# Order of attention's first steps: columns ahead of the q and k weight splits, V's weights behind the first transposition

## The chip, the cores and the metric

The kernel runs on one core of a Trainium2 chip. Its time is device microseconds of one execution, and the figure used for comparison is the median over several runs. A profile is taken of one further execution; its rows give times from the start of its span, which is the time from the first to the last instruction on the core.

## The reference

The input `x` has 8 sequences of 512 tokens with 512 channels, in float32. Two residual sublayers follow one another:

```
x = x + layernorm(attn(layernorm(x)))          # 16 heads of 32, rotary q and k, causal softmax, @ w_o
x = x + layernorm(block(layernorm(x)))
    block:  h = x + attention2(rmsnorm(x))     # latent kv and q, half of each head rotary, causal
            h + moe(rmsnorm(h))                # one shared expert, 7 routed ones, top 2
```

For the change only the first attention's opening matters. With `n = layernorm(x[0])`, it computes `q, k, v = n @ w_qkv`, in three blocks of 512 columns, then turns q and k by the rotary tables and forms each head's scores.

## The kernel before, in words

Attention works through "cores" (one attention of one sequence: the two sublayers' attentions of the 8 sequences give 16) and within each through four groups of four heads, so the first core has the groups 0 to 3. All work of all cores stands in one list of steps, written by `attention_order` (line 251). Each engine runs through that same list and issues only the instructions which that step has for it. The order on every engine's queue is therefore the order of the list, and an engine that waits in one step holds up all its later steps. From group 0's M onward the list is woven by `merged` (line 213) from shares of TensorE's columns; ahead of it the order is written out by hand.

Products keep float32 accuracy by splitting each operand in two: a high part (a copy by ScalarE to a rounded type) and a low part (VectorE subtracts the high part from the operand). Each product is then three matmuls: high by high, high by low, low by high.

The steps of the opening, with their lines:

- `NL` loads the rows of a sequence (line 510) and, the first time, all weights behind them on SP's queue (lines 432 to 445). `LS`, `LR`, `LN` normalise the rows on VectorE and GpSimd.
- `XT k` transposes one block of 128 channels on TensorE (line 1046); ScalarE copies the columns as high part `xh` (line 689) and VectorE makes the low part `xl` (line 913) and frees the bank.
- `WQ k`, eight of them, split one 128x512 tile of q's and k's weights: ScalarE line 680, VectorE line 908. The tiles come in the order of the channel blocks, two to a block. `WV k`, four of them, split V's weights by the same two lines.
- `P n w k` is a quarter (6 matmuls, line 1053) of a projection of group n. On the first core w picks the half of the tokens, and q and k of the group come out side by side, 256 columns. A whole P has 24 matmuls; its quarters 0 and 2 use the channel blocks 0 and 1, its quarters 1 and 3 the blocks 2 and 3. Behind the last quarter VectorE rotates the result (lines 859, 861, 863) and frees the bank; GpSimd adds the rotation's two parts (line 615). So P 0 0 and P 0 1 make the first and second rotation, P 1 0 the third and P 1 1 the fourth.
- `T n w` transposes q (w = 0) or k (w = 1) of a group on TensorE (line 1137), once both of its halves are rotated; ScalarE copies the high part (line 699), VectorE subtracts (line 921). Behind T of k, SP issues 12 transfers that build the group's stacks, three for each head (line 480).
- `S n h part` are the scores of one head in three parts (line 1171) which alternate between two banks; VectorE takes their row maxima (line 939) and frees the bank. `M n` transposes all maxima of a group (line 1182).
- `V c half q` is a quarter (6 matmuls, line 1053) of V; ScalarE copies each half out (line 806).

XT, P, T and V share two banks, `middle`, in the order of the list.

Two semaphores matter. `qkv_in` counts the two weight loads (q and k together, and V), and ScalarE waits for both ahead of its first split (line 789). `weights_low` counts VectorE's splits: TensorE waits for 8 ahead of its first P and for 12 ahead of its first V (lines 1240 to 1243). `turn_in` counts the later loads of V's weights.

Of the kernel before, what the change touches and what calls it, by code (L numbers as in the profile page):

```python
# [26 lines left out]
P = 128  # L27
D = 512
CT = D // P
T = 512  # L30
# [69 lines left out]
def quarters(*step):  # L100
    return [(*step, k) for k in range(4)]
# [149 lines left out]
def attention_order(cores):  # L251

    yield from [("NL", 0), *(("LS", 0, t) for t in range(TT)), ("LR", 0), *(("LN", 0, t) for t in range(TT)),
                *(("WQ", k) for k in range(2 * CT)), *(("XT", 0, k) for k in range(CT)), *quarters("P", 0, 0),
                *quarters("P", 0, 1), ("NL", 1), *(("WV", k) for k in range(CT)),
                *quarters("P", 1, 0), ("T", 0, 0), ("T", 0, 1), *quarters("P", 1, 1)]
    for h in range(GH):
        yield from [("S", 0, h, part) for part in range(3)]
        if h < 2:
            yield from quarters("V", 0, h)  # L260
    yield from [("T", 1, 0), ("T", 1, 1), ("M", 0)]
    groups = NG * cores
    for n in range(groups):
        yield from merged(head_group(n, groups), projections_between(n // NG, n % NG, cores))
    f, n = cores - 1, groups - 1
    yield "O", n
    for t in range(TT):
        yield "I", n, t
    for t in range(TT):
        yield from quarters("Y", f, t)  # L270
    yield "HS", f
# [22 lines left out]
def attention_layers(nc, x, weights, tables, ln1_w, x1_out, xin_kept, h_out, summed, parts_kept, x_slots, blocks):  # L294
# [4 lines left out]
    with ExitStack() as ctx:  # L299
# [37 lines left out]
        probs = [sb(f"probs{j}", [P, GH, T - P * j]) for j in range(TT)]  # L337
# [19 lines left out]
        qkv_in = semaphore("qkv_in")  # L357
# [3 lines left out]
        turn_in = semaphore("turn_in")  # L361
# [62 lines left out]
        with nc.Block() as block:  # L424

            @block.sync
            def _(sp):
# [3 lines left out]
                def load_weights():  # L431
                    sp.dma_start(rope1[:, :, :, :], tables[0]).then_inc(rope_in, 16)
                    columns = w_qkv.rearrange(by_c, p=P)
                    sp.dma_start(raw_qk, columns[:, :, 0:2 * D]).then_inc(qkv_in, 16)
                    sp.dma_start(probs[0][:, :, :], columns[:, :, 2 * D:3 * D]).then_inc(qkv_in, 16)
                    sp.dma_start(wo[:, :, :], w_o.rearrange(by_c, p=P)).then_inc(wo_in, 16)
                    sp.dma_start(rope2[:, :, :, :], tables[1]).then_inc(rest_in, 16)
                    sp.dma_start(ln1w[:, :], ln1_w).then_inc(rest_in, 16)
                    sp.dma_start(rows[:, :, KEYS], rope_k.rearrange(by_c, p=P)).then_inc(rest_in, 16)
                    sp.dma_start(rows[:, :, LATENTS[0]], kv_d.rearrange(by_c, p=P)).then_inc(rest_in, 16)  # L440
                    sp.dma_start(rows[:, :, LATENTS[1]], q_d.rearrange(by_c, p=P)).then_inc(rest_in, 16)
                    sp.dma_start(wku[:, :], k_u).then_inc(rest_in, 16)
                    sp.dma_start(wvu[:, :], v_u).then_inc(rest_in, 16)
                    sp.dma_start(wq2[:, :, 0, :], q_u.rearrange("p (h d) -> p h d", h=NH)).then_inc(rest_in, 16)
                    sp.dma_start(wq2[:, :, 1, :], rope_q.rearrange("p (h d) -> p h d", h=NH)).then_inc(rest_in, 16)
                    sp.wait_ge(consts, N_CONSTS)
# [226 lines left out]
            def _(act):  # L673
# [5 lines left out]
                def split(to, raw):  # L679
                    act.activation(to, raw, ACT.Copy).then_inc(weights_high, 1)  # L680
# [92 lines left out]
                for step, *which in order:  # L773
                    if step == "XT" and which == [2, 0]:
                        act.wait_ge(rest_in, 16 * N_REST)
                    if step == "T":
                        take_high(*which)
                    if step == "O":
                        take_output(*which)
                    if step == "PV" and which[1] == 1 and which[0] < NR * blocks:  # L780
                        clear(which[0])
                    if step == "ST":
                        exps(*which)
                    if step == "M":
                        take_negmax(*which)
                    if step == "WQ":
                        k, = which
                        if k == 0:
                            act.wait_ge(qkv_in, 16 * 2)
                        mine = slice(k % 2 * D, k % 2 * D + D)  # L790
                        split(wqk[:, 0, k // 2, mine], raw_qk[:, k // 2, mine])
                    if step == "WV":
                        k, = which
                        split(wturn[:, 0, k, :], probs[0][:, k, :])
                    if step == "WS":
                        k, = which
                        if k == 0:
                            act.wait_ge(rest_in, 16 * N_REST)
                        split(second_high[:, k, :], rows[:, k, :])
                    if step == "V" and which[2] == 3:  # L800
                        c, part, _ = which
                        half, pair = divmod(part, 2)
                        if c > 0 and pair == 0:
                            act.wait_ge(pv_done, TT * (NG * (c - 1) + 2 * half + 2))
                        act.wait_ge(*middle.full(("V", c, part)))
                        act.activation(v[:, 2 * pair:2 * pair + 2, half * 2 * P:(half + 1) * 2 * P],
                                       middle.bank(("V", c, part)).rearrange("p (t k) -> p t k", t=2), ACT.Copy)\
                           .then_inc(middle.release(("V", c, part)), 1)
                    if step == "Y" and which[2] == 3 and core_of(which[0])[1] == 0:
                        f, t, _ = which  # L810
                        if t == 0:
                            act.wait_ge(*middle.full(("XT", f + 1, CT - 1)))
                        copy(("Y", f, t), normed[:, t, :])
                    if step == "KU" and which[1] == 3:
                        plain_keys(which[0])
                    if step == "YN":
                        norm_y(*which)
                    if step == "XR":
                        rms_rows(*which)
                    if step == "XI":  # L820
                        norm_rows(*which)
                    if step == "XT":
                        columns(*which)
                    if step == "LAT" and which[2] == 3:
                        p, m, _ = which
                        copy(("LAT", p, m), latT[:, m, :])
# [204 lines left out]
            def _(pe):  # L1031
# [26 lines left out]

                def turned_in(p):
                    if p >= 2:  # L1060
                        pe.wait_ge(turn_in, 16 * (p // 2))

                def latents(p, m, c):

# [172 lines left out]

                pe.wait_ge(consts, N_CONSTS)
                for step, *which in order:
                    if step == "P" and which == [0, 0, 0]:  # L1240
                        pe.wait_ge(weights_low, 2 * CT)
                    if step == "V" and which == [0, 0, 0]:
                        pe.wait_ge(weights_low, 3 * CT)
                    if step == "P" and which == [2 * NG, 0, 0]:
                        pe.wait_ge(rest_in, 16 * N_REST)
                    if step == "XT":
                        columns(*which)
                    if step == "LAT":
                        latents(*which)
                    if step == "P":  # L1250
                        project(*which)
                    if step == "KR":
                        rotated_keys(*which)
                    if step == "KU":
                        plain_keys(*which)
                    if step == "T":
                        transpose_group(*which)
                    if step == "V":
                        values(*which)
                    if step == "S":  # L1260
                        scores(*which)
                    if step == "M":
                        transpose_max(*which)
                    if step == "ST":
                        scores_less_max(*which)
                    if step == "PV":
                        times_v(*which)
                    if step == "SM":
                        sums(*which)
                    if step == "Y":  # L1270
                        output(*which)
# [1125 lines left out]
```

## Time and profile before

| what | value |
|---|---|
| median of 3 runs | 2364.48 us (2362.02 to 2365.16) |
| profiled execution's own time | 2375.47 us |
| its span | 2373.6 us |
| mean granted TensorE clock | 0.953 |
| TensorE busy | 2125.7 us, 90% |
| VectorE busy | 1549.9 us, 65% |
| ScalarE busy | 1068.3 us, 45% |
| GpSimd busy | 1066.9 us, 45% |

A busy share is a mean over the whole span. In a timeline row the first number is the start, the second the duration of the instruction or of the run of like instructions that the row merges, and the bracket at its end gives the idle time of the engine ahead of it and what ended it. PE is TensorE, DVE is VectorE, ACT is ScalarE, POOL is GpSimd, SP is the engine that issues most transfers. L908 is line 908 of the kernel.

### The profile page before, as it was taken

To read this page: it belongs to the slowest core of one execution; us is meant where nothing else is said; L and a number is where in the kernel's file an instruction comes from. 1 tells how busy PE (TensorE), PEld (TensorE's weight loads), DVE (VectorE), ACT (ScalarE), POOL (GpSimd) and SP (SyncE) were. 2 spreads that over 40 slices of the span, in tenths; PEclk is the share of its full clock that TensorE was granted. 3 is DMA by queue.
4 is the path that set the end of the run, shared out by engine and by line. 5 is a ranking of instruction groups with operands and counts; after the bars stand their busy time and mean duration, and the time that the engine had idled before them with its cause. 6 is when DMAs were issued, how large, how long until landed. Compare 5 with 4: busy or idle time off the path is not lost. (4 is left out here: it accounts for less than half of the span.)

```text
span 2373.6 us, 38332 instructions
## 1 busy us (share of the span) xinstructions
PE 2125.7 (90%) x12880; PEld 1516.8 (64%) x12880; DVE 1549.9 (65%) x4272; ACT 1068.3 (45%) x2166; POOL 1066.9 (45%) x1092
## 2 busy tenths in 40 slices
PE   5799989999989999998999999898597999999993
PEld 4576565766756667665666766553365788888872
DVE  5676767677666776666777676774475555665557
ACT  2345454434554433445443355542332455555543
POOL 1445654455564444645545455543255133333322
PEclk9999999999999999998999999997799999999997
DMA  5554456544555645554656455342566788877896
GB/s 165 161 135 143 143 160 206 152 143 116 167 155 172 177 135 153 152 150 126 179 164 183 126 154 141 108 124 56 204 223 236 228 209 211 195 194 188 216 270 222
DMA packets 226527, 400.00 MB, mean 169 GB/s; under 512 B 25118, under 2 KB 95646, under 8 KB 222238
## 3 DMA queue, kind: packets, MB, share of 16 engines
q1 hardware_dynamic: 162590, 297.86, 42.6%
q0 software_dynamic: 17792, 39.99, 8.7%
q10 hardware_dynamic: 45952, 59.71, 7.0%
q8 instruction: 105, 1.72, 0.3%
q14 instruction: 88, 0.72, 0.1%
HBM read 147.85 MB, written 148.44 MB: 125 GB/s over the span
## 5 line engine op out<-in xcount | busy, mean ns | idle before, releaser
L939 DVE CUSTOM_DVE_ANT_0 unused<-score,mask 128x128 bf16<-128x128 f32 (+3 forms) x1024 | 467.8, 486 | 275.4 <-PE score L1171 255.3
L725 ACT ACTIVATE probs<-scoresT 128x512 f32<-128x512 f32 (+3 forms) x1024 | 426.8, 437 | 463.5 <-PE scoresT L1194 449.0
L1194 PE MATMUL scoresT<-stacks 97*128 97x256 f32 (+2 forms) x1024 | 402.1, 408 | 35.4 <-ACT probs L725 26.8
L639 POOL TENSOR_TENSOR probs<-probs 128x1536 f32<-128x1536 f32 (+1 forms) x128 | 374.9, 2929 | 38.4 <-PE out_ps L1208 29.3
L1171 PE MATMUL score<-stacks 96*128 96x256 f32 (+2 forms) x1024 | 350.6, 387 | 29.8 <-DVE rowmax L939 28.1
L628 POOL TENSOR_SCALAR_AFFINE_SELECT probs<-probs 128x512 f32<-128x512 f32 x256 | 163.8, 640 | 368.0 <-ACT probs L725 367.8
L1194 PEld LDWEIGHTS scoresT<-stacks 97*128 97x128 f32 x1024 | 196.6, 195 | 163.3 <-ACT probs L725 96.4
L1171 PEld LDWEIGHTS score<-stacks 96*128 96x128 f32 x1024 | 185.1, 197 | 166.0 <-issue 125.1
L1836 POOL DMA_INDIRECT h_summed<-y,goal x88 | 141.4, 1607 | 294.2 <-ACT y L1932 274.1
L1233 PE MATMUL middle<-wo,outT 128*128 128x512 f32 x512 | 259.5, 597 | 0.0
L956 DVE RECIPROCAL total<-sum_ps 128x128 f32<-128x128 f32 x256 | 235.1, 938 | 36.3 <-PE sum_ps L1219 31.8
L1208 PE MATMUL out_ps<-probs,V 128*32 128x512 f32 (+3 forms) x2048 | 202.7, 469 | 10.9 <-POOL probs L628 10.8
L2246 PE MATMUL into<-xh,wh 128*128 128x512 f32 x480 | 199.1, 415 | 12.9 <-DVE wl L1986 7.6
L1053 PE MATMUL middle<-wqk,xh 128*128 128x256 f32 x1024 | 195.8, 285 | 2.9 <-DVE xl L913 1.6
L2246 PE MATMUL into<-xl,wh 128*128 128x512 f32 x480 | 191.8, 399 | 0.0
L2246 PE MATMUL into<-xh,wl 128*128 128x512 f32 x480 | 191.2, 398 | 0.0
L1053 PEld LDWEIGHTS middle<-wqk,xh 128*128 128x128 f32 x1024 | 167.5, 193 | 8.5 <-issue 5.0
L2148 DVE SCALAR_TENSOR_TENSOR acts<-acts,into 128x512 f32<-128x512 f32 x60 | 41.3, 688 | 184.1 <-issue 93.4
L615 POOL TENSOR_TENSOR qk<-qk,turned 128x512 f32<-128x512 f32 x64 | 82.8, 1294 | 158.2 <-DVE turned L863 158.2
L1053 PE MATMUL middle<-wturn,xh 128*128 128x256 f32 x768 | 146.0, 286 | 0.0
L699 ACT ACTIVATE parts<-middle 128x512 fp32r<-128x512 f32 x128 | 74.6, 597 | 158.3 <-PE middle L1137 156.6
L1053 PE MATMUL middle<-wqk,xl 128*128 128x256 f32 x512 | 144.8, 283 | 0.0
(196 smaller groups left out, 4046.7 us busy)
## 6 DMA issues: line engine op xcount, KB each, us to landing
stacks<-parts SPq DMA_DIRECT2D x768, 128.0 KB, 2.4
x_slots<-mask ACTq DMA_DIRECT2D x56, 1032.0 KB, 5.2
xr<-x_slots SPq DMA_DIRECT2D x22, 1032.0 KB
wturn<-parts_kept SPq DMA_DIRECT2D x7, 2048.0 KB, 8.6
raw<-in_gates SPq DMA_DIRECT2D x24, 512.0 KB
raw<-in_ups SPq DMA_DIRECT2D x24, 512.0 KB
raw<-in_downs SPq DMA_DIRECT2D x24, 512.0 KB
normed<-in_L_attn_x SPq DMA_DIRECT2D x8, 1024.0 KB, 6.2
```

Source lines behind the costliest of these rows:

```text
L628: pool.affine_select(out=diagonal, in_=diagonal, compare_op=ALU.is_ge, fill=0.0, base=0, pattern=[[0, GH], [1, P]], channel_multiplier=-1)\
L639: pool.tensor_tensor(probs[0][:, :, P * j:T], probs[0][:, :, P * j:T], probs[j][:, :, :], ALU.add)\
L725: act.activation(probs[j][:, h, 0:width], scoresT[:, u % ST_BANKS, first:first + width], ACT.Exp, scale=SCALE).then_inc(exp_done, 1)
L939: ins = dve.tensor_tensor_reduce(unused[t][:, :], score.bank(name)[:, first:first + width], mask[:, T - width:T], 1.0, MASKED, ALU.add, AL ...
L956: dve.reciprocal(total[:, mine], sum_ps[:, mine]).then_inc(inverted, 1)
L1053: ins = pe.matmul(to, left[a], right[b], start=(first and n == 0), stop=(last and n == 2))
L1171: ins = pe.matmul(score.bank(name)[:, first:first + width], heads[0:ROWMAX, 0, h, t * P:(t + 1) * P], heads[0:ROWMAX, 1, h, 0:width], star ...
L1194: pe.matmul(scoresT[:, u % ST_BANKS, 0:T - first], heads[0:ROWMAX + 1, 1, h, j * P:(j + 1) * P], heads[0:ROWMAX + 1, 0, h, first:T], start ...
L1208: ins = pe.matmul(out_ps[h * HD:(h + 1) * HD, P * j:T], v[:, j, head:head + HD], probs[j][:, h, :], start=(j == 0), stop=(j == TT - 1))
L1233: ins = pe.matmul(middle.bank(name), tile_of(outT, (NG * f + c) % OUTS, t), wo[:, c, :], start=(c == 0), stop=(c == CT - 1))
L1836: pool.indirect_dma_start(out=summed, out_offset=bass.IndirectOffsetOnAxis(ap=goal[:, k % XR, t:t + 1], axis=0), in_=y[:, k % GIVEN, t, :] ...
L2246: ins = pe.matmul(to, left, right, start=(first and n == 0), stop=(last and n == len(pairs) - 1))
```

## The change

The four XT steps now come ahead of the eight WQ. The four WV steps move from ahead of P 1 0 to behind T 0 1. The eight quarters of V, which stood in two blocks of four behind the scores of heads 0 and 1, now stand one by one behind parts 0 and 1 of each of the four heads. V's weights are counted on `turn_in` and no longer on `qkv_in`, so that WQ waits for q's and k's load alone, WV for V's, and each later wait on `turn_in` counts one load more. TensorE's first quarter of P waits for 4 low weight tiles, and its second for 8.

```diff
-                *(("WQ", k) for k in range(2 * CT)), *(("XT", 0, k) for k in range(CT)), *quarters("P", 0, 0),
-                *quarters("P", 0, 1), ("NL", 1), *(("WV", k) for k in range(CT)),
-                *quarters("P", 1, 0), ("T", 0, 0), ("T", 0, 1), *quarters("P", 1, 1)]
+                *(("XT", 0, k) for k in range(CT)), *(("WQ", k) for k in range(2 * CT)), *quarters("P", 0, 0),
+                *quarters("P", 0, 1), ("NL", 1), *quarters("P", 1, 0), ("T", 0, 0), ("T", 0, 1),
+                *(("WV", k) for k in range(CT)), *quarters("P", 1, 1)]
+    values = quarters("V", 0, 0) + quarters("V", 0, 1)
     for h in range(GH):
-        yield from [("S", 0, h, part) for part in range(3)]
-        if h < 2:
-            yield from quarters("V", 0, h)
+        for part in range(3):
+            yield "S", 0, h, part
+            if part < 2:
+                yield values.pop(0)
...
-                    sp.dma_start(probs[0][:, :, :], columns[:, :, 2 * D:3 * D]).then_inc(qkv_in, 16)
+                    sp.dma_start(probs[0][:, :, :], columns[:, :, 2 * D:3 * D]).then_inc(turn_in, 16)
...
-                            act.wait_ge(qkv_in, 16 * 2)
+                            act.wait_ge(qkv_in, 16)
...
                     if step == "WV":
                         k, = which
+                        if k == 0:
+                            act.wait_ge(turn_in, 16)
...
-                        pe.wait_ge(turn_in, 16 * (p // 2))
+                        pe.wait_ge(turn_in, 16 * (p // 2 + 1))
...
-                    if step == "P" and which == [0, 0, 0]:
-                        pe.wait_ge(weights_low, 2 * CT)
+                    if step == "P" and which in ([0, 0, 0], [0, 0, 1]):
+                        pe.wait_ge(weights_low, CT * (which[2] + 1))
```

## Rows read from the trace of the kernel before

**Rows 1.** The page's first section: busy time, share and instructions of each engine.

```profile
PE 2125.7 (90%) x12880; PEld 1516.8 (64%) x12880; DVE 1549.9 (65%) x4272; ACT 1068.3 (45%) x2166; POOL 1066.9 (45%) x1092
```

**Rows 2.** Windows: stretch, length, each engine's busy us (instructions), granted clock, DMA share, GB/s.

```profile
25.90:31.30 5.40, 5.38 (x25) 5.40 (x26) 0.00 (x0) 1.07 (x3) 0.00 (x0) 1.00 0.48 182
32.00:37.00 5.00, 5.00 (x46) 5.00 (x44) 3.16 (x8) 0.00 (x0) 2.26 (x2) 1.00 0.00 0
42.00:46.00 4.00, 4.00 (x23) 4.00 (x23) 0.69 (x1) 0.27 (x1) 0.29 (x1) 0.57 0.34 76
46.00:49.00 3.00, 1.39 (x9) 0.88 (x7) 2.39 (x8) 0.00 (x0) 1.09 (x1) 1.00 0.88 204
49.00:53.00 4.00, 4.00 (x22) 4.00 (x21) 0.78 (x4) 0.00 (x0) 0.19 (x1) 0.57 0.73 167
55.00:61.00 6.00, 5.01 (x34) 3.92 (x34) 3.59 (x16) 0.60 (x1) 0.00 (x0) 1.00 0.00 0
62.00:78.00 16.00, 13.64 (x95) 10.43 (x94) 8.43 (x25) 8.53 (x20) 6.82 (x5) 1.00 0.51 128
```

**Rows 3.** Timeline of 13 to 26 us: the transpositions, columns and weight splits.

```profile
13.54 1.94 PE L1046 MATMUL middle<-ident,normed 128*128 128x128 f32 x8 [13.54 <-DVE normed L847]
...
14.78 1.28 ACT L680 ACT_TABLE_LOAD   x1 [14.78 <-DMA probs<-in_L_attn_w_qkv]
16.07 4.27 ACT L680 ACTIVATE wqk<-qk 128x512 fp32r<-128x512 f32 x8
16.74 4.91 DVE L908 TENSOR_TENSOR wqk<-qk,wqk 128x512 fp32r<-128x512 f32 x8 [3.34 <-ACT wqk L680]
...
21.56 1.28 DVE L913 SCALAR_TENSOR_TENSOR xl<-middle,xh 128x512 fp32r<-128x512 f32 x2
...
22.30 1.97 PE L1046 MATMUL middle<-ident,normed 128*128 128x128 f32 x8 [6.81 <-DVE xl L913]
23.45 0.60 ACT L689 ACTIVATE xh<-middle 128x512 fp32r<-128x512 f32 x1 [2.14 <-PE middle L1046]
24.08 0.69 DVE L913 SCALAR_TENSOR_TENSOR xl<-middle,xh 128x512 fp32r<-128x512 f32 x1 [1.24 <-ACT xh L689]
...
24.93 0.69 DVE L913 SCALAR_TENSOR_TENSOR xl<-middle,xh 128x512 fp32r<-128x512 f32 x1 [0.16 <-ACT xh L689]
...
25.91 0.76 PE L1053 MATMUL middle<-wqk,xh 128*128 128x256 f32 x2 [1.65 <-DVE xl L913]
```

**Rows 4.** Timeline of 36 to 43 us: V's splits, the third rotation, T of k.

```profile
36.03 1.82 POOL L615 TENSOR_TENSOR qk<-qk,turned 128x512 f32<-128x512 f32 x1 [1.76 <-DVE turned L863]
36.03 3.57 DVE L908 TENSOR_TENSOR wturn<-probs,wturn 128x512 fp32r<-128x512 f32 x4
...
36.94 0.28 PE L1053 MATMUL middle<-wqk,xl 128*128 128x256 f32 x1
...
39.53 0.68 DVE L859 TENSOR_TENSOR qk<-middle,rope 128x512 f32<-128x512 f32 x1
...
40.98 0.66 PE L1137 MATMUL middle<-ident,qk 128*128 128x128 f32 x4 [2.35 <-DVEq L890]
...
42.30 0.69 DVE L921 TENSOR_TENSOR parts<-middle,parts 128x512 fp32r<-128x512 f32 x1 [0.60 <-ACT parts L699]
```

**Rows 5.** Timeline of 43 to 62 us: stacks, first scores and maxima, M.

```profile
43.08 7.85 SPq L480 DMA_DIRECT2D stacks<-parts  x12
...
46.90 0.68 PE L1171 MATMUL score<-stacks 96*128 96x256 f32 x3 [0.53 <-DMA stacks<-parts]
...
47.96 0.29 DVE L939 CUSTOM_DVE_ANT_0 unused<-score,mask 128x128 bf16<-128x128 f32 x1 [0.20 <-DVE turned L863]
...
59.85 0.28 DVE L939 CUSTOM_DVE_ANT_0 unused<-score,mask 128x128 bf16<-128x128 f32 x1
...
61.69 0.08 DVE L939 DVE_READ_ACCUMULATOR2_ANT rowmax<- 128x1 f32 x1
61.92 0.27 PE L1182 MATMUL score<-ident,rowmax 128*16 128x128 f32 x1
```

## The prediction

> **What bounds the kernel now.** I read the page's busy shares first: TensorE is busy 2125.7 us, 90% of the 2373.6 us span [rows 1], and after the first group of heads the engines repeat one order whose steps start from each other, not from a clock time. The change touches only what is issued ahead of the transposition of group 0's maxima (I call it M), at 61.92 us [rows 5]. So the question is how much earlier M starts; what follows keeps its order. The window table comes second, for TensorE's two speeds: 25 matmuls of 256 columns in 5.40 us from 25.9 (0.216 us each) and 46 in 5.00 us from 32 (0.109 us each) [rows 2]. The first is the lower level of 1.2 GHz, although the clock column still prints 1.00 there; in the stretches from 42 and from 49 the column itself prints a mean of 0.57, which is about 3.4 us of 4.0 at 0.50.
>
> The timelines come third, and they show three stalls in the opening. First, ScalarE waits until 14.78 for V's weights, loads its table, splits eight weight tiles, and only then takes the first two banks of columns, so TensorE idles 6.81 us before its second pair of transpositions; the reader should see that VectorE's last operation ahead of the first projection ends at 25.62 (24.93 + 0.69) and the first matmul starts at 25.91 [rows 3]. Second, VectorE's four splits of V's weights (36.03, 3.57 us) stand between the second and third rotation: the third starts at 39.53, although its matmuls had ended at 37.22 (36.94 + 0.28), and TensorE waits 2.35 us for the bank [rows 4]. Third, the scores of the four heads alternate with V's matmuls in large pieces: from the first scores at 46.90 to M pass 15.02 us, while one head's maxima take 1.92 us back to back (59.85 to 61.77) [rows 5].
>
> **Front: columns ahead of the weight splits.** Rebuilt from the lags in [rows 3]: transposition at 13.54; ScalarE 1.15 us behind (22.30 to 23.45), 14.69; the table load, which comes with the first activation, 1.28, to 15.97; VectorE 0.63 behind (23.45 to 24.08), 16.60; the second pair of transpositions 0.74 behind (21.56 to 22.30), 17.34; its low columns 1.78 behind (22.30 to 24.08), 19.12, and 0.85 later (24.08 to 24.93), 19.97; the splits from 20.66. Eight take 4.91 us, so VectorE ends at 25.57, against 25.62 before. ScalarE's eight start about 19.9 at 0.53 us each (4.27 / 8) and stay ahead. VectorE does the same twelve operations and ends when it ended; what is new is that the first 6 of the first 24 matmuls wait for four splits only (23.12) and are done in that time, and 18 wait for all eight. At the lower level the six are 6 x 0.216 = 1.30 us. But the clock rose between 31.3 and 32 after nearly 6 us of matmuls, and if it rises then again, the six are in effect taken from the fast stretch: 6 x 0.109 = 0.65 us. Bounds: 0 (they start early and nothing behind gains) and 2.4 us (1.30, plus a rise some 2 us earlier, of which half is saved). I take 0.65, since the unbroken run starts at the same moment as before.
>
> **Middle: V's weights behind the first transposition.** The third rotation follows its matmuls' end at 37.22 by some 0.1 us (none to the 0.29 between 25.62 and 25.91), 37.32 and not 39.53: 2.2 us, bounds 1.9 and 2.3. With the front, T of k starts at 40.98 - 2.2 - 0.65 = 38.13. T of q comes before it: GpSimd's addition ends at 37.85, or earlier without V's splits beside it [rows 4]. The splits are not gone. ScalarE's four queue behind its second T copy, where its next task is a V copy. VectorE's four queue behind its second T subtraction, which ends at 42.30 + 0.69 - 2.85 = 40.14; they take 2.46 us at 0.614 each or 3.57 as measured, to 42.6 or 43.7, and the fourth rotation (1.45, from 39.53 to the freed bank at 40.98) and the first maximum wait behind them: ready at 44.1 or 45.2. Meanwhile the stacks are issued from 43.08 - 2.85 = 40.23; the first scores follow them by 3.82 us, at 44.05, and the first maximum by another 1.06, at 45.11 [rows 5]. So the stack transfers hide the splits to within 0.1 us; without that cover they cost up to 3.57 us. TensorE's first quarter of V needs them by about 44.5, within the cover. The renamed semaphore adds one load to each later threshold and delays nothing.
>
> **Scores with V's quarters between them.** Per head VectorE needs 1.92 us, the three stack transfers are issued every 1.96 us (7.85 / 4) [rows 5], and TensorE has 12 V matmuls and 1408 score columns (5.5 times 256): 17.5 x 0.109 = 1.91 us at the higher level, 17.5 x 0.216 = 3.8 at the lower. All three pace alike at the higher level; the two score banks make them wait a little for each other, and I take 2.1 us a head. With 1.06 to the first maximum and 0.15 to M (61.77 to 61.92) that is 1.06 + 4 x 2.1 + 0.15 = 9.6 us in place of 15.02: a gain of 5.4. At the lower level throughout it is 4 x 3.8 + 0.5 = 15.7, a loss of 0.7. These are the bounds, and the clock decides between them. The last projection ends about 41.4 (38.13, 0.66 for T of k, 24 x 0.109), and TensorE then waits some 2.6 us for the stacks. Before, 46 to 49 with 1.39 of 3.00 us busy stood ahead of the low stretch from 49 [rows 2]. I therefore count one low stretch of 3.4 us: 0.9 head is done in it and not 1.6, so 0.7 x 2.1 = 1.5 us are lost. Gain 3.9.
>
> **Sum.** 0.65 + 2.2 + 3.9 = 6.75, so 6.7 us. The profiled execution took 2375.47 us, 1.87 more than its span: 2375.47 - 6.7 = 2368.8. The runs' median of 2364.48 is 11 us below that execution; the gain is of the opening alone, so it is carried over unscaled: 2357.8.
>
> **Rivals.**
> - *The clock stays high.* For it: shorter gaps than the 2.35 us of [rows 4], and V's matmuls in the gaps of the scores. Against: the wait of 2.6 us. Gain 0.65 + 2.2 + 5.4 = 8.2, which is 2356.3; with an early rise in the front up to 9.9.
> - *The interleaving pays nothing:* scores and V's quarters all run at the lower level. Against: from 55 to 61, with V's matmuls and scores, 1.00 was granted at 5.01 of 6.00 us busy [rows 2]. Gain 0.65 + 2.2 - 0.7 = 2.1: 2362.4.
> - *Slower: the low level outlasts the opening.* Short bursts of scores and quarters, with waits on two banks between them, keep TensorE at 1.2 GHz past M. Before, 62 to 78 was granted 1.00 with 13.64 us busy of 16 [rows 2]; at half speed that costs 13.64 less the 2.36 of waits, some 11.3. With only 2.1 gained ahead: 2364.5 - 2.1 + 11.3 = 2373.7. It decides once more than about 4.2 us past M pass at the low level, as half of that is lost. The Trainium skill's "TensorE: Matmul & The Clock Gate", section "A second HAM failure mode: psum-queue depth-cycling", speaks for this rival: a kernel that cycles through PSUM banks idles TensorE briefly between groups, so often that its clock swings between both levels. The trace agrees in part only: the low stretch from 49 followed scores with waits, while 55 to 61 held 1.00.
> - *The gain is lost later, or the change doesn't do all it says:* the front swap is empty and later stretches at 0.50 are longer, at 1.7 us for each further 3.4. Against: the order after M is the same on every engine. Gain about 3: 2361.5.
>
> **Chances.** Forecast 0.52, high clock 0.20, no pay 0.13, lost later 0.09, slower 0.06. A measurement of this kernel tells about 0.2% (4.7 us) from no change. The forecast lies 2 us beyond that, and 0.02 of its 0.52 go to the band; the high clock is beyond it; no pay and lost later lie within it but for 0.01. So faster 0.70, same 0.23, slower 0.07. The range takes the forecast, the high clock to a gain of 9.5, and the small gains down to 1.9: 2355.0 to 2362.6; the likeliest case's own is 2355.8 to 2360.
>
> **What would show it.** Column copies on ScalarE from 16.0 and its weight splits from 19.9; the first projection matmul at about 23.3 and their unbroken run from 25.9; T of k at 38.1; V's splits on VectorE between 40 and 44; first scores at 44.1; M at 55.2 (53.7 with a high clock, near 60 with a low one); and from M to the end of the span 2311.7 us (2373.6 - 61.92). It would be wrong by a run that doesn't start at 25.9, a first maximum over 1.5 us behind its scores, a clock at 0.50 behind M, or a tail off 2311.7 by more than 2 us.

## The result and the profile after

| | kernel before | changed kernel | ratio, 95% interval |
|---|---|---|---|
| first comparison, 15 runs each | 2364.48 us | 2357.6 us | 0.9969 [0.9956, 0.9981] |
| a second one, later, 29 and 12 runs | 2361.84 us | 2357.22 us | 0.9982 [0.9971, 0.9994] |
| profiled execution | 2375.47 us | 2355.85 us | |
| its span | 2373.6 us | 2354.1 us | |
| M in that profile | 61.92 us | 55.31 us | |

The change makes the kernel faster by 0.2 to 0.3%, and both intervals lie below 1. By its first comparison it is 7.3 us (2364.48 x 0.0031; 4.5 to 10.4), by the second 4.3 us (1.4 to 6.8). The forecast was 6.7 us. The two profiled executions differ by 19.6 us, but only 6.6 of that lies ahead of M; what the other 13 us are is a matter of its own, below.

The opening of the changed kernel is read in its timeline (start, duration, engine and line, operation, and in the bracket the idle time ahead and what ended it; `...` stands for rows left out):

```profile
13.76 1.94 PE L1050 MATMUL middle<-ident,normed 128*128 128x128 f32 x8 [13.76 <-DVE normed L851]
...
14.94 1.28 ACT L691 ACT_TABLE_LOAD   x1 [14.94 <-PE middle L1050]
16.23 1.08 ACT L691 ACTIVATE xh<-middle 128x512 fp32r<-128x512 f32 x2
...
17.61 1.97 PE L1050 MATMUL middle<-ident,normed 128*128 128x128 f32 x8 [1.90 <-DVE xl L917]
...
20.11 4.26 ACT L682 ACTIVATE wqk<-qk 128x512 fp32r<-128x512 f32 x8
...
20.85 4.90 DVE L912 TENSOR_TENSOR wqk<-qk,wqk 128x512 fp32r<-128x512 f32 x8
...
23.40 0.80 PE L1057 MATMUL middle<-wqk,xh 128*128 128x256 f32 x2 [3.82 <-DVE wqk L912]
...
25.80 0.80 PE L1057 MATMUL middle<-wqk,xh 128*128 128x256 f32 x2 [0.76 <-DVE wqk L912]
...
33.82 0.69 DVE L863 TENSOR_TENSOR qk<-middle,rope 128x512 f32<-128x512 f32 x1 [2.34 <-PE middle L1057]
...
36.64 0.69 DVE L863 TENSOR_TENSOR qk<-middle,rope 128x512 f32<-128x512 f32 x1 [1.47 <-PE middle L1057]
...
38.11 0.66 PE L1141 MATMUL middle<-ident,qk 128*128 128x128 f32 x4 [0.73 <-DVEq L894]
...
40.04 2.49 DVE L912 TENSOR_TENSOR wturn<-probs,wturn 128x512 fp32r<-128x512 f32 x4
40.21 7.80 SPq L482 DMA_DIRECT2D stacks<-parts  x12
...
44.05 0.50 PE L1175 MATMUL score<-stacks 96*128 96x256 f32 x2 [2.07 <-DMA stacks<-parts]
...
44.59 0.29 DVE L943 CUSTOM_DVE_ANT_0 unused<-score,mask 128x128 bf16<-128x128 f32 x1 [0.79 <-PE score L1175]
...
55.31 0.27 PE L1186 MATMUL score<-ident,rowmax 128*16 128x128 f32 x1
```

Against [rows 3], the 6.81 us wait of TensorE for its second pair of transpositions is 1.90, VectorE ends its splits at 25.75 (20.85 + 4.90) where it ended the front at 25.62, and the projection starts in two pieces, 6 matmuls at 23.40 and the run from 25.80. Against [rows 4], the third rotation follows the second by 2.82 us, where V's splits made it 5.00 (34.53 to 39.53), and T of k waits 0.73 us and not 2.35. V's splits end at 42.53 (40.04 + 2.49), while the first scores wait for the stack transfers until 44.05; the splits take 2.49 us in place of 3.57. Against [rows 5], the stage from first scores to M takes 11.26 us in place of 15.02.

TensorE's clock, in the window table of the changed kernel (stretch, length, busy us of TensorE, its weight loads, VectorE, ScalarE and GpSimd with their instructions, granted clock, DMA share, GB/s):

```profile
26.00:30.00 4.00, 4.00 (x19) 4.00 (x20) 0.00 (x0) 0.00 (x0) 0.00 (x0) 1.00 0.48 184
32.00:37.00 5.00, 4.86 (x42) 4.68 (x42) 1.71 (x4) 0.00 (x0) 2.20 (x2) 1.00 0.00 0
41.90:44.10 2.20, 0.13 (x2) 0.06 (x1) 1.89 (x5) 0.00 (x0) 0.16 (x1) 1.00 0.88 199
45.50:49.00 3.50, 3.50 (x18) 3.40 (x17) 1.84 (x9) 0.00 (x0) 0.00 (x0) 0.52 0.89 208
50.00:54.00 4.00, 4.00 (x32) 3.85 (x32) 3.59 (x16) 0.37 (x1) 0.00 (x0) 1.00 0.00 0
55.40:71.40 16.00, 13.90 (x97) 10.62 (x95) 8.86 (x25) 8.88 (x21) 7.24 (x6) 1.00 0.54 137
```

The first row is at the lower level by its pace (19 matmuls in 4.00 us), as in [rows 2]. Then TensorE stands nearly still for the stacks from 41.9 to 44.1, and behind that comes one stretch at 1.2 GHz (0.52 from 45.5 to 49.0). Behind M, 55.4 to 71.4 answers to 62 to 78 of before and is granted 1.00 as there.

### The profile page after: what moved, and what is told of

Same layout as the page of the kernel before. It is cut to its first block and busy times, and to the rows that moved or that the text cites. A ratio compares the mean times of both kernels' runs of the same rounds, so it can differ in the third digit from the quotient of the medians.

```text
span 2354.1 us, 38332 instructions
## 1 busy us (share of the span) xinstructions
PE 2119.7 (90%) x12880; PEld 1513.2 (64%) x12880; DVE 1548.4 (66%) x4272; ACT 1068.2 (45%) x2166; POOL 1067.3 (45%) x1092
```

## The experiments

Two times from each profile decide most of it: M, and the tail, which is the span less M. A single execution's time can't tell the steps apart, since one kernel's executions spread over some 15 us (before: 2358.77 to 2373.43 in the first comparison). In the table, the rotations, T of k and the first scores are the starts of their first instruction, and the last column but one says whether the clock fell to the lower level between the first scores and M. The whole set, in us from the start of the span:

| kernel | first transposition | first rotation | second | T of k | first scores | M | scores to M | low clock in it | tail |
|---|---|---|---|---|---|---|---|---|---|
| before | 13.54 | 31.48 | 34.53 | 40.98 | 46.90 | 61.92 | 15.02 | yes | 2311.7 |
| x_before (the same) | 13.69 | 31.59 | 34.34 | 40.79 | 46.73 | 60.14 | 13.41 | no | 2298.4 |
| x_front | 13.64 | 29.97 | 32.73 | 39.18 | 45.11 | 60.20 | 15.09 | yes | 2298.4 |
| x_sem | 13.41 | 28.50 | 31.26 | 37.71 | 43.64 | 57.05 | 13.41 | no | 2299.8 |
| x_wv | 13.62 | 30.98 | 33.73 | 38.02 | 43.95 | 56.92 | 12.97 | no | 2295.3 |
| x_inter | 13.53 | 31.12 | 33.88 | 40.33 | 46.35 | 56.18 | 9.83 | no | 2296.5 |
| x_nointer | 13.32 | 29.24 | 32.00 | 36.29 | 42.20 | 57.91 | 15.71 | yes, twice as long | 2299.3 |
| x_nogate | 13.56 | 31.10 | 33.86 | 38.15 | 44.06 | 55.41 | 11.35 | yes | 2300.8 |
| changed kernel | 13.76 | 30.12 | 33.82 | 38.11 | 44.05 | 55.31 | 11.26 | yes | 2298.8 |
| r_after (the same) | 13.55 | 29.42 | 32.18 | 36.47 | 42.37 | 53.66 | 11.29 | yes | 2299.9 |
| x_lead | 13.40 | 29.75 | 32.86 | 37.16 | 43.15 | 52.52 | 9.37 | no | 2295.9 |
| x_weave | 13.69 | 25.89 | 28.64 | 32.93 | 38.87 | 48.71 | 9.84 | no | 2295.2 |
| x_both | 13.60 | 25.69 | 28.44 | 32.73 | 38.73 | 48.11 | 9.38 | no | 2301.7 |
| r_both (the same) | 13.39 | 25.61 | 28.37 | 32.66 | 38.60 | 48.02 | 9.42 | no | 2293.9 |

The times of the single steps, as ratios to the kernel before run beside them, decide little: x_sem 0.999 [0.997, 1.001], x_wv 0.9986 [0.9968, 1.0004], x_inter 0.9984 [0.9965, 1.0003], x_nointer 0.999 [0.9972, 1.0008], x_nogate 0.9979 [0.9962, 0.9995], and the kernel before itself (x_before) 0.9994 [0.9975, 1.0012]. So what each step is worth is read from the marks above, each from one profile.

**x_front: only the front**, which is the swap shown here with the renamed semaphore and the split gate of the change (V's splits and V's blocks as before).

```diff
-                *(("WQ", k) for k in range(2 * CT)), *(("XT", 0, k) for k in range(CT)), *quarters("P", 0, 0),
+                *(("XT", 0, k) for k in range(CT)), *(("WQ", k) for k in range(2 * CT)), *quarters("P", 0, 0),
```

> Of the change only the front: columns ahead of the q and k weight splits, V's load on its own semaphore, two gates for the first projection. V's splits and V's quarters stay where they were before. Read is the start of M (61.92 us before, 55.31 after). Theory: VectorE's twelve operations end when they ended, so the second weight split run ends near 25.7, the second rotation comes about 0.7 earlier, V's splits still stand between second and third rotation, T of k at about 40.3, and M at 61.3 if the clock falls and rises as before (a gain of 0.65). Rival 1, the front swap is empty: M at 61.9. Rival 2, the first six matmuls bring the clock's rise forward by 2 us or more: M at 60 or earlier. The run's time can't tell 0.65 us; only M can.

M came at 60.20, 1.7 us ahead of the first profile of before, between the theory's 61.3 and the second rival's 60; the ratio 0.9998 [0.998, 1.0016] can't tell. T of k lies 1.8 us ahead, more than twice the 0.65 of the forecast. The reason is the rise of the clock: the first rotation came 1.6 us sooner after the first transposition (16.33 against 17.94), and the second followed it by 2.76 us, which is the pace of the higher level, so the rise had not stayed where it was. The second rival, a rise brought forward by the first six matmuls, fits this in part, but one profile can't show that they did it: in x_before, which has no such six, the clock rose early as well (34.34 - 31.59 = 2.75 us between the rotations), and M came at 60.14.

**x_sem: only the renamed semaphore**, in the order and with the gate of before.

```diff
...
-                            act.wait_ge(qkv_in, 16 * 2)
+                            act.wait_ge(qkv_in, 16)
...
```

The lines left out move V's load to `turn_in`, as in the change.

> Of the change only the renamed semaphore: the order of steps and the single gate of 8 weight tiles are those of before, but ScalarE's first split waits for q's and k's load alone. Theory: in the old order ScalarE was held by V's load until 14.78, while q's and k's load (issued at 1.84, 10.2 us to landing) is there at about 12.0; table load to 13.3, splits from 13.3, VectorE's from 14.0 to 18.9, the second pair of transpositions near 19.6 and the first projection at about 23.2 in place of 25.91. M then comes 2.7 us earlier, near 59.2. If so, the semaphore alone brings more in the old order than the front swap does in the new one. Rival: both loads land together, or VectorE's normalisation until 13.4 and the transpositions hold the start; the first projection stays within 0.5 us of 25.91 and M of 61.9.

```profile
11.95 1.28 ACT L680 ACT_TABLE_LOAD   x1 [11.95 <-DMA qk<-in_L_attn_w_qkv]
13.24 4.27 ACT L680 ACTIVATE wqk<-qk 128x512 fp32r<-128x512 f32 x8
...
23.09 0.77 PE L1055 MATMUL middle<-wqk,xh 128*128 128x256 f32 x2 [1.66 <-DVE xl L915]
```

For the first projection the theory holds to 0.1 us: in this timeline it starts at 23.09 and not 25.91, with all 24 matmuls in one run. T of k is 3.3 us earlier. M at 57.05 is 4.9 us earlier and not 2.7; 1.6 of that is a stage without a low stretch, most of the rest an earlier rise. In the old order this one wait brings more than the swap of columns and splits did. In the changed kernel nothing of it should be left, because there the first activation waits for the transposition until 14.94 and the first weight split starts at 20.11, both past the 14.78 at which V's weights had landed in the first profile of before; no run has the change without it.

**x_wv: only V's weight splits behind T of k.**

```diff
-                *quarters("P", 0, 1), ("NL", 1), *(("WV", k) for k in range(CT)),
-                *quarters("P", 1, 0), ("T", 0, 0), ("T", 0, 1), *quarters("P", 1, 1)]
+                *quarters("P", 0, 1), ("NL", 1), *quarters("P", 1, 0), ("T", 0, 0), ("T", 0, 1),
+                *(("WV", k) for k in range(CT)), *quarters("P", 1, 1)]
```

> Of the change only V's weight splits moved behind T of k; front and scores as before. Theory: the third rotation starts 0.1 us behind its matmuls' end, near 37.3, T of k at 38.8 (2.2 us earlier), first scores at 44.7, first maximum not later than 1.1 us behind them, and M at 59.7 (2.2 earlier) with the same stretches of low clock; up to 1.7 earlier still if the fourth projection, now with a shorter gap ahead of it, keeps the high clock, since the scores wait for the stacks anyway, nothing of that reaches M. Rival: the splits come back as a wait of the maxima or of V's first quarter, M 61 or later.

Second to third rotation took 2.83 us (33.73 to 36.56) in place of 5.00: 2.17 us, the step's price as forecast. M at 56.92 is earlier than the theory's 59.7, because of the clock: 0.8 us by an earlier second rotation, from an earlier rise in the front, and 2.05 from a stage with no low stretch. The rival (the splits come back as a wait) is out.

**x_inter: only V's quarters between the scores.**

```diff
+    values = quarters("V", 0, 0) + quarters("V", 0, 1)
     for h in range(GH):
-        yield from [("S", 0, h, part) for part in range(3)]
-        if h < 2:
-            yield from quarters("V", 0, h)
+        for part in range(3):
+            yield "S", 0, h, part
+            if part < 2:
+                yield values.pop(0)
```

> Of the change only the eight quarters of V between the scores; front and V's splits as before. Theory: first scores stay at 46.9; the stage from them to M takes 9.6 us at the higher clock throughout and 11.1 with one low stretch of 3.4 us, in place of 15.02, so M at 56.5 to 58.0 (gain 3.9 to 5.4). Rival 1, the quarters delay the maxima as much as they fill: M at 61.5 to 62.6. Rival 2, the gain comes mainly of the earlier steps and a different clock: gain under 2.

```profile
40.00:45.00 5.00, 4.63 (x25) 4.31 (x26) 1.60 (x3) 0.60 (x1) 1.28 (x1) 0.66 0.20 45
46.30:56.20 9.90, 9.84 (x73) 9.19 (x73) 7.96 (x35) 1.59 (x3) 1.29 (x1) 1.00 0.48 111
```

In these two windows the low stretch lies in the fourth projection, ahead of the stage; the stage itself is granted 1.00, TensorE is busy in 9.84 of its 9.90 us, and it takes 9.83 us from first scores to M (9.6 reckoned). M at 56.18 is 0.3 ahead of the theory's 56.5, since the first scores came 0.55 early. Both rivals are out.

**x_nointer: the changed kernel with V's quarters in two blocks.** The edit is the one above, undone.

> The changed kernel with V's quarters in two blocks of four as before. Theory: first scores at about 44.0 as with the change, and from them to M 13.0 to 13.4 us without a stretch of low clock in between, 15.0 with one, as in the five profiles with blocks so far; M at 57.0 to 59.0, 1.7 to 3.7 behind the changed kernel. Rival: with the other two edits in place the blocks cost nothing any more, M at 55.5.

M at 57.91 is 2.6 us behind the changed kernel's first profile and 4.25 behind its second, whose first scores lie 0.2 from its own. The stage took 15.71 us against 11.26 and 11.29, and the theory's 15.0 for one low stretch is passed because the clock was low from 42 to 49, twice as long. So the blocks still cost time with the other edits in place, and the rival is out; how much at an equal clock, this run can't tell.

```profile
42.20:57.90 15.70, 13.71 (x72) 11.62 (x73) 7.26 (x32) 1.51 (x3) 1.18 (x1) 0.78 0.30 70
```

**x_nogate: the changed kernel with one gate of eight tiles.**

```diff
-                    if step == "P" and which in ([0, 0, 0], [0, 0, 1]):
-                        pe.wait_ge(weights_low, CT * (which[2] + 1))
+                    if step == "P" and which == [0, 0, 0]:
+                        pe.wait_ge(weights_low, 2 * CT)
```

> The changed kernel with the first projection waiting for all eight weight tiles again, so that its first six matmuls no longer run ahead of the last splits. Theory: the unbroken run starts at about 25.8 as with the change, but with 24 matmuls and not 18, so the first rotation comes 1.3 us (6 x 0.216) later than the changed kernel's, 17.7 behind the first transposition in place of 16.36; T of k and M come 0.65 to 1.3 later for the same clock. That would say that the front's whole gain is the split gate, and the swap of columns and splits by itself gives nothing. Rival: the swap by itself gives part of it, and the first rotation comes within 0.7 us of the changed kernel's.

```profile
25.59 0.80 PE L1057 MATMUL middle<-wqk,xh 128*128 128x256 f32 x2 [6.22 <-DVE wqk L912]
...
31.10 0.69 DVE L863 TENSOR_TENSOR qk<-middle,rope 128x512 f32<-128x512 f32 x1 [5.56 <-PE middle L1057]
```

The first rotation came 17.54 us behind the first transposition (31.10 - 13.56), 1.2 later than with the gate and within the 17.36 to 17.94 of the four kernels that still have before's whole front (the two profiles of before, x_wv, x_inter). So by these marks the swap alone brings nothing and the split gate is the front's gain. T of k and M, though, stand where the first profile of the changed kernel has them (55.41 and 55.31): there the clock rose later (the second rotation follows the first by 3.70 us, here by 2.76) and took back the difference. Against the second profile of the changed kernel they are 1.7 and 1.75 later. M alone would have misled.

**x_before: the kernel before once more.** No edit.

> The kernel before once more, for a second profile. From M to the end of the span its first profile took 2311.7 us, the changed kernel 2298.8 and the single edits 2295 to 2300, although no step behind M differs. Theory: that first profiled execution was a slow one of a kernel whose executions scatter over some 15 us, and the tail of this one is 2290 to 2305 with the same order; M itself moves too, by up to 2 us, as the stretches of low clock fall differently against the steps. Rival: the order of the opening reaches past M, the tail is 2311 again within 2 us.

```profile
41.50:45.00 3.50, 3.43 (x16) 3.43 (x17) 0.71 (x2) 0.58 (x1) 0.59 (x1) 0.52 0.18 40
46.70:60.10 13.40, 10.82 (x72) 8.92 (x72) 8.06 (x35) 1.48 (x3) 1.27 (x1) 1.00 0.36 82
```

The same kernel's M came at 60.14, 1.8 us earlier: from 46.70 the clock was 1.00 to M, and only the stretch at 41.5 was low. The tail was 2298.4, so the theory holds and the rival is out. For the 13 us, the windows of 1700 to 1900 in the first profile of before, in this one and in the changed kernel's:

```profile
1700.00:1900.00 200.00, 176.98 (x844) 131.12 (x843) 122.27 (x432) 75.38 (x129) 77.86 (x80) 0.95 0.62 211
```

```profile
1700.00:1900.00 200.00, 187.08 (x923) 141.77 (x922) 130.78 (x447) 85.12 (x147) 84.62 (x84) 0.98 0.70 227
```

```profile
1700.00:1900.00 200.00, 187.10 (x907) 142.00 (x906) 128.71 (x427) 83.78 (x144) 84.28 (x84) 0.97 0.70 232
```

TensorE did 10 us less work in that stretch of the first profile, in the expert layer; the second profile of the same kernel did as much as the changed one. Set beside the second profile matmul by matmul, the first is 1.8 us late at M, level at 1680 us (0.1 late), 16.3 late at 1840 and 17.0 at 1900. So the lag arose between 1680 and 1840, over a thousand microseconds behind the opening, and the 1.8 us of M had gone by then: a single execution's end says little of its opening. Why that one execution lagged there stays open.

**x_lead: two of V's quarters ahead of the first scores.**

```diff
     values = quarters("V", 0, 0) + quarters("V", 0, 1)
+    yield values.pop(0)
+    yield values.pop(0)
     for h in range(GH):
         for part in range(3):
             yield "S", 0, h, part
-            if part < 2:
+            if part < 2 and values:
                 yield values.pop(0)
```

> The changed kernel with the first two quarters of V ahead of the first scores, the other six between the scores of heads 0 to 2. Theory: TensorE stood idle from about 42.0 to 44.05 for the stacks and the clock fell behind that, which cost 1.5 of the stage's 11.26 us. The two quarters (from 42.6, when V's splits end, 0.65 each) fill that wait, the clock stays at 1.00 until M, and with two quarters less between the scores M comes at 53.4 to 53.8 (1.5 to 1.9 earlier than 55.31). Rival: the clock falls all the same, or the scores now wait for the quarters: M at 55 or later.

```profile
41.60:52.50 10.90, 10.24 (x72) 9.19 (x73) 8.55 (x35) 1.50 (x3) 1.29 (x1) 1.00 0.56 128
```

The wait was filled, the window shows 1.00 throughout, and M came at 52.52, 2.8 us ahead of the first profile of the changed kernel and 1.1 ahead of the second. Of the stage, 1.9 us went (11.26 to 9.37), the most that was reckoned; the rest is an earlier T of k, so M lies ahead of the theory's 53.4. The ratio of 0.9978 [0.9958, 0.9997] can't be told from the changed kernel's. One profile can't prove that the filled wait kept the clock up: x_weave has no quarters ahead of its scores, waits 2.07 us, and keeps 1.00 too, and so does x_wv with a wait of 2.05.

**x_weave: another front.**

```diff
-                *(("XT", 0, k) for k in range(CT)), *(("WQ", k) for k in range(2 * CT)), *quarters("P", 0, 0),
+                *(("WQ", k) for k in range(4)), ("XT", 0, 0), ("XT", 0, 1), ("WQ", 4), ("WQ", 5), ("XT", 0, 2), ("XT", 0, 3),
+                ("WQ", 6), ("WQ", 7), *quarters("P", 0, 0),
```

> The changed kernel with another front: four weight splits, the first two columns, two splits, the last two columns, two splits. Theory: VectorE's twelve operations are the front's bound, and the changed order leaves it idle from 13.6 to 16.9 although q's and k's weights are there at 12.0. With splits first it starts at about 13.9 and ends near 21.8; the first projection starts near 20.7 and runs unbroken, 24 matmuls, where 18 started at 25.8 before: 3.8 us earlier (5.1 less six matmuls at 0.216). M at 51.5 with the same clock behind, within 1.7 for the clock. Rival: the weight splits ahead of the columns hold the transpositions so long that the first projection starts no earlier than 23.2, as with the renamed semaphore alone; M at 53.5 or later.

```profile
12.19 1.28 ACT L683 ACT_TABLE_LOAD   x1 [12.19 <-DMA qk<-in_L_attn_w_qkv]
...
14.15 2.50 DVE L913 TENSOR_TENSOR wqk<-qk,wqk 128x512 fp32r<-128x512 f32 x4 [0.61 <-ACT wqk L683]
...
20.55 1.28 DVE L913 TENSOR_TENSOR wqk<-qk,wqk 128x512 fp32r<-128x512 f32 x2
20.93 0.76 PE L1058 MATMUL middle<-wqk,xh 128*128 128x256 f32 x2 [1.66 <-DVE xl L918]
...
48.71 0.27 PE L1187 MATMUL score<-ident,rowmax 128*16 128x128 f32 x1
```

VectorE's twelve operations end at 21.83 (21.8 reckoned), the projection starts at 20.93 in one run, and T of k comes 19.24 us behind the first transposition, against 22.92 in r_after and 24.35 in the first profile of the changed kernel: 3.7 to 5.1. M at 48.71 is 6.6 ahead of the first profile, more than the 3.8 reckoned and the 1.7 allowed for the clock together: 5.2 of it lie ahead of T of k, as the rise in the front had come early as well, and 1.4 in a stage without a low stretch. Ratio 0.9967 [0.9952, 0.9982].

**x_both: the woven front and the two quarters**, and **r_after** and **r_both**, the changed kernel and this one once more with the same runs of before.

> Both of these in one: the woven front and two quarters of V ahead of the scores. Theory: the gains add, M at 49.5 to 50.5 (5 to 6 us ahead of the changed kernel's 55.31, 11.5 to 12.5 ahead of the kernel before's 61.92), and all of it reaches the end, as nothing behind M changes: median some 0.5% below the kernel before, its interval clear of none. Rival 1: V's splits no longer hide, as VectorE now has less time before the scores: M at 51.5 or later. Rival 2: the opening's gain is given back behind M, and the time stands at the changed kernel's 0.997 of before or above.

> The changed kernel once more beside the next one, on one chip and with the same runs of before. Theory: ratio 0.996 to 0.998; M at 53.7 to 55.4, the lower with no stretch of low clock between first scores and M; from M to the end 2295 to 2302.

> The woven front with two quarters of V ahead of the scores once more, for a direct comparison. Theory: M at 48 to 49 and the tail as everywhere, so 5 to 7 us less than the changed kernel and a ratio of 0.994 to 0.996. Rival: part of the opening's gain is given back behind M; the ratio is no better than the changed kernel's by more than 0.001.

x_both had M at 48.11, ahead of the theory's 49.5 to 50.5, and a ratio of 0.9952 [0.9931, 0.9973]. A low stretch came in it only 7 us behind M:

```profile
55.30:58.70 3.40, 3.40 (x16) 3.31 (x16) 2.23 (x5) 1.09 (x2) 1.87 (x2) 0.50 0.87 203
```

Side by side, r_after had 2357.22 us (0.9982 [0.9971, 0.9994], a little short of the 0.996 to 0.998 expected) and r_both 2347.25 us (0.9940 [0.9921, 0.9959]): it beats both the kernel before and the changed one, with intervals that don't touch. Its M was 5.6 us ahead of r_after's, at the theory's figure; r_after's own M of 53.66 was the lowest expected, but not by the reason expected, a stage without a low stretch: it had one.

```profile
42.30:45.70 3.40, 3.33 (x15) 3.33 (x16) 1.21 (x6) 0.00 (x0) 1.26 (x1) 0.51 0.89 204
```

Its M came early by the front, where the clock rose sooner. The ratio of r_both is 0.0042 better than r_after's, 9.9 us, more than M explains but with intervals of some 3 and 4.5 us each way.

## Why the prediction came out as it did

- **What bounds, and that the gain reaches the end.** Held. M moved by 6.61 us between the first two profiles and by 6.48 between the second ones (60.14 to 53.66), and the times by 7.3 and 4.3 us. That the two shifts of M agree is luck in their parts. From the first transposition to the second rotation, from there to T of k, and from the first scores to M, the first pair gained 0.93, 2.16 and 3.76 us, the second 2.02, 2.16 and 2.12. Thirteen of the fourteen profiles have a tail of 2293.9 to 2301.7 whatever their opening.
- **The tail of 2311.7 us.** This is the step that missed. The prediction named a tail more than 2 us off as a sign that it was wrong, and the changed kernel's was 2298.8. The number came from one execution that was 11 us above the median, which the prediction noted and then used unexamined. The sum wasn't touched, as only the opening entered it, but as a test the figure was worthless: tails of one kernel differ by more than 2 us (2301.7 and 2293.9 for x_both and r_both).
- **Front, 0.65 us.** The start times hold (splits from 20.85 and end 25.75, each 0.2 later with the first transposition; matmuls from 23.40 and 25.80). The term was too small: it held the clock's rise at a fixed time, and halved the price of the six matmuls for that. From the first transposition to the second rotation, five profiles with the split gate took 20.06, 18.63, 19.09, 18.68 and 19.46 us, and five without it 20.99, 20.65, 20.11, 20.35 and 20.30: 1.30 us in the mean, the size of the unhalved price of six matmuls, within a scatter of 1.4 us. (x_sem and the woven fronts are left out, as their weight splits start earlier.) In the first pair of profiles it was 0.93, and the later start of the transposition took 0.22 of that back, so T of k came at 38.11 where 38.13 was reckoned. Whether the six matmuls bring the rise forward stays open, as the second rotation moves by 0.88 us among the five without the gate too.
- **Middle, 2.2 us.** Held: 5.00 to 2.82 us between second and third rotation, 2.18. The splits hid under the stack transfers, and took 2.49 us, the shorter of the two figures given; so the first maximum followed the scores by 0.54 us and not 1.06.
- **Scores, 9.6 us at the higher level and 1.5 more for one low stretch.** The new stage held: 9.83 and 9.84 without (x_inter, x_weave), 11.26, 11.35 and 11.29 with one. Heads 3 and 4 paced at about 2.2 us (50.65 to 52.83, and to 55.1) for the 2.1 taken; the shorter wait for the first maximum made up for it.
- **What was not seen:** the stage before is a draw too. In blocks it takes 12.97 to 13.41 us without a low stretch and 15.0 to 15.1 with one, so 15.02 was the dear draw and was set against the dear draw of the new one. At equal clock the quarters bring 3.1 to 3.8 us (12.97 and 13.41 against 9.84 and 9.83; 15.02 and 15.09 against 11.26 and 11.35). The 3.9 of the sum is close to that by luck: in the second pair, with a cheap draw before and a dear one after, the stage gained only 2.12.
- **The rivals.** The slower one is out: 1.00 was granted from 55.4 to 71.4. Quarters between scores on two banks ran 9.83 us at 1.00 in x_inter. The section "A second HAM failure mode: psum-queue depth-cycling" of the Trainium skill's "TensorE: Matmul & The Clock Gate", which tells of a kernel whose clock swings so, spoke for this rival; the trace of x_inter doesn't agree for this stage. "No pay" is out by x_inter. "Lost later", with its gain of about 3, lies outside the first comparison's interval though inside the second's; r_both, whose time fell by no less than its M, speaks against it. Its empty front swap is what x_nogate shows, but the split gate carried the front. "The clock stays high" is no rival of the change but a draw of each execution: two profiles of the changed kernel had the low stretch in the stage, and x_inter, with the same stage, had it ahead.

## What to carry to other kernels

Before reordering steps at an opening, list what every engine has at hand while it waits: here ScalarE and VectorE stood idle with q's and k's weights landed, and a wait that counted one load too many cost 2.8 us, more than the reordering that passed it by. When two orders end the same chain on the same engine at the same time, look for consumers that need a part of it only; here the split gate was the front's whole gain, by x_nogate. And take a second profile before using a figure of one execution as a test: M moved by 1.65 and 1.78 us between two profiles of one kernel, with the draw of the clock.

## What the runs showed of the hardware

TensorE's granted clock is not a function of the program alone: the kernel before had 15.02 and 13.41 us for one stage, with low stretches from 42 and from 49 in one execution and from 41 alone in the other. The rise behind the first matmuls moved as well: the second rotation followed the first by 3.70 us in one profile of the changed kernel and by 2.76 in the other. A low stretch cost 1.5 us in the interleaved stage and 1.6 to 2.1 in the blocked one. VectorE's four splits took 3.57 to 3.58 us in all five profiles in which they started with one of GpSimd's additions, which then took 1.82 to 1.83, and 2.49 us in the nine in which they stood apart from it, though under the stack transfers; the addition then took 1.27 to 1.29. In the first profile of before the whole loss is in the second of the four splits, of 1.76 us; the others took 0.68 to 0.69.
